# Wq and Wk on SP's queue behind the first context, and new orders of all queues, in a gated attention block

### Which function is being tuned?

```python
# _layernorm(x): (x - mean) / sqrt(var + 1e-5) along the last axis
query = einsum('bnc,dc->bnd', ctx, Wq) + bq          # D = 128, C = 256
key   = einsum('bnc,dc->bnd', ctx, Wk) + bk
attention = softmax(einsum('bnd,bmd->bnm', query, key), axis=-1)
x = x + tanh(g_xattn) * einsum('bln,bmn->blm', _layernorm(x), attention)
o = einsum('bln,nk->blk', _layernorm(x), weight) * scale
v = maximum(norm(o, axis=-1), 1e-7)
o = o * (tanh(v) / (v + 1e-7))
o = o * minimum(0.99 / maximum(norm(o, axis=-1), 1e-7), 1.0)
x = x + tanh(g_ffn) * o
```

### Which lines change?

SP issues the first context, then Wq, then Wk, and only then x; ScalarE no longer issues the two weights. The lists of SP, GpSimd, ScalarE, VectorE and TensorE are put into new orders. No call is added to or taken from the lists but the two loads. `load_wqk` is new:

```diff
 # SP
+            def load_wqk(i):
+                sp.dma_start(wqk_rows[:, i * C:(i + 1) * C], (wq, wk)[i]).then_inc(wqk_in, 16)
...
             load_ctx(0)
+            load_wqk(0)
+            load_wqk(1)
             load_x(0, 0)
...
             turn_p(0, 0)
-            load_x(1, 2)
             turn_p(0, 1)
             turn_p(0, 2)
             turn_p(0, 3)
+            turn_x(0, 2)
+            load_x(1, 2)
+            turn_x(0, 3)
             load_x(1, 3)
+            turn_p(1, 0)
             load_x(2, 0)
-            turn_x(0, 2)
             load_x(2, 1)
-            load_x(2, 2)
-            turn_x(0, 3)
-            load_x(2, 3)
-            turn_p(1, 0)
-            turn_x(1, 0)
             turn_p(1, 1)
             turn_p(1, 2)
             turn_p(1, 3)
+            turn_x(1, 0)
+            load_x(2, 2)
+            turn_x(1, 1)
             load_ctx(3)
-            turn_x(1, 1)
+            turn_x(1, 2)
...
 # ScalarE
-            act.dma_start(wqk_rows[:, 0:C], wq).then_inc(wqk_in, 16)
-            act.dma_start(wqk_rows[:, C:2 * C], wk).then_inc(wqk_in, 16)
             act.dma_start(b_q[:, :], bq.rearrange("(d a) -> d a", a=1)).then_inc(bias_in, 16)
...
 # VectorE
             moments_x(0, 0)
             copy_ct2(0, 1)
             stats_x(0, 1)
+            moments_x(0, 1)
             stats_x(0, 2)
-            moments_x(0, 1)
-            moments_x(0, 2)
             stats_x(0, 3)
             x_lo(0, 0)
+            moments_x(0, 2)
             weights_qk_lo()
...
 # TensorE
             energy(0, 1)
+            turn_ctx(2, 0)
             energy(0, 2)
+            turn_ctx(2, 1)
             energy(0, 3)
-            turn_ctx(2, 0)
             project(1, 0)
             project(1, 1)
-            turn_ctx(2, 1)
+            project(2, 0)
             energy(1, 0)
+            project(2, 1)
             energy(1, 1)
             energy(1, 2)
-            project(2, 0)
-            project(2, 1)
             energy(1, 3)
+            energy(2, 0)
             attend(0, 0)
+            energy(2, 1)
             attend(0, 1)
             turn_weights_max()
-            energy(2, 0)
-            energy(2, 1)
+            attend(0, 2)
             energy(2, 2)
-            attend(0, 2)
             attend(0, 3)
             energy(2, 3)
             attend(1, 0)
+            attend(1, 1)
             turn_ctx(3, 0)
-            attend(1, 1)
+            attend(1, 2)
             turn_ctx(3, 1)
             ffn(0, 0)
+            ffn(0, 1)
             project(3, 0)
+            attend(1, 3)
             project(3, 1)
-            ffn(0, 1)
-            attend(1, 2)
...
```

More of the change, by code:

```diff
@@ L226, in _ @@
             turn_p(1, 3)
+            turn_x(1, 0)
+            load_x(2, 2)
+            turn_x(1, 1)
             load_ctx(3)
-            turn_x(1, 1)
+            turn_x(1, 2)
+            turn_z(0, 0)
+            load_x(2, 3)
             load_x(3, 0)
+            turn_z(0, 1)
+            turn_x(1, 3)
             load_x(3, 1)
-            turn_z(0, 0)
-            turn_z(0, 1)
+            turn_x(2, 0)
             load_x(3, 2)
-            turn_x(1, 2)
+            turn_z(0, 2)
             turn_p(2, 0)
-            turn_x(1, 3)
+            turn_z(0, 3)
             turn_p(2, 1)
[L238 to L244, removed]
             load_x(3, 3)
             turn_z(1, 0)
+            turn_p(2, 2)
+            store(0, 0)
+            turn_p(2, 3)
+            turn_x(2, 1)
+            turn_z(1, 1)
             store(0, 1)
-            turn_z(1, 1)
             turn_x(2, 2)
-            store(0, 2)
             turn_x(2, 3)
             turn_z(1, 2)
+            store(0, 2)
             turn_p(3, 0)
@@ L256, in _ @@
             turn_p(3, 1)
+            turn_z(2, 0)
             turn_p(3, 2)
@@ L259, in _ @@
             store(0, 3)
-            turn_z(2, 0)
+            turn_x(3, 1)
+            turn_z(2, 1)
             store(1, 0)
             store(1, 1)
-            turn_x(3, 1)
             turn_x(3, 2)
-            turn_z(2, 1)
-            store(1, 2)
-            store(1, 3)
             turn_z(2, 2)
             turn_z(2, 3)
+            store(1, 2)
             turn_x(3, 3)
-            store(2, 0)
+            store(1, 3)
             turn_z(3, 0)
@@ L274, in _ @@
             turn_z(3, 2)
+            store(2, 0)
             store(2, 1)
@@ L363, in _ @@
             rstd_x(0, 3)
+            norm_x(0, 3)
             scale_weights(0)
@@ L368, in _ @@
             mean_x(1, 0)
-            mean_x(1, 1)
-            norm_x(0, 3)
             rstd_x(1, 0)
             norm_x(1, 0)
+            mean_x(1, 1)
+            mean_x(1, 2)
             rstd_x(1, 1)
             norm_x(1, 1)
-            mean_x(1, 2)
+            rstd_x(1, 2)
+            norm_x(1, 2)
             mean_x(1, 3)
-            rstd_x(1, 2)
+            mean_x(2, 0)
+            mean_x(2, 1)
             rstd_y(0, 0)
-            mean_x(2, 0)
             norm_z(0, 0)
-            mean_x(2, 1)
+            rstd_y(0, 1)
             rstd_x(1, 3)
-            norm_x(1, 2)
-            norm_x(1, 3)
-            rstd_y(0, 1)
             norm_z(0, 1)
             rstd_x(2, 0)
+            norm_x(1, 3)
             mean_x(2, 2)
@@ L392, in _ @@
             norm_z(0, 2)
+            norm_x(2, 1)
             rstd_y(0, 3)
+            norm_z(0, 3)
             mean_x(2, 3)
-            norm_z(0, 3)
             norm_o(0, 0)
-            norm_x(2, 1)
+            mean_x(3, 0)
             rstd_y(1, 0)
+            norm_z(1, 0)
             rstd_x(2, 2)
-            norm_z(1, 0)
-            mean_x(3, 0)
             rstd_y(1, 1)
+            mean_x(3, 1)
+            rstd_x(2, 3)
             norm_x(2, 2)
+            rstd_y(1, 2)
             norm_z(1, 1)
-            rstd_x(2, 3)
-            mean_x(3, 1)
+            norm_o(0, 1)
+            rstd_x(3, 0)
+            norm_z(1, 2)
             norm_x(2, 3)
-            norm_o(0, 1)
-            rstd_y(1, 2)
-            norm_z(1, 2)
+            rstd_x(3, 1)
+            norm_x(3, 0)
+            rstd_y(1, 3)
             mean_x(3, 2)
-            rstd_y(1, 3)
-            rstd_x(3, 0)
+            mean_x(3, 3)
             norm_z(1, 3)
-            mean_x(3, 3)
-            norm_x(3, 0)
-            rstd_x(3, 1)
+            norm_x(3, 1)
+            rstd_y(2, 0)
             rstd_x(3, 2)
-            norm_x(3, 1)
+            norm_z(2, 0)
             norm_o(1, 0)
[L421 to L424, removed]
             rstd_y(2, 1)
             norm_z(2, 1)
+            norm_x(3, 2)
+            rstd_x(3, 3)
             norm_x(3, 3)
+            norm_o(1, 1)
             rstd_y(2, 2)
+            rstd_y(2, 3)
             norm_z(2, 2)
-            norm_o(1, 1)
-            rstd_y(2, 3)
             norm_z(2, 3)
             rstd_y(3, 0)
+            norm_o(2, 0)
             norm_z(3, 0)
-            norm_o(2, 0)
             rstd_y(3, 1)
@@ L565, in _ @@
             copy_wqk()
+            x_hi(0, 0)
             weights_qk_hi()
-            x_hi(0, 0)
             copy_q(0, 0)
@@ L570, in _ @@
             copy_ct(1, 0)
-            gate_tanh()
             x_hi(0, 2)
             exp(0, 0)
+            turn_hi(2, 0)
+            row_factor(0, 0)
             exp(0, 1)
-            row_factor(0, 0)
+            exp(0, 2)
             p_hi(0, 0)
             row_factor(0, 1)
-            exp(0, 2)
+            turn_hi(2, 1)
             p_hi(0, 1)
-            turn_hi(2, 0)
             row_factor(0, 2)
+            copy_q(1, 0)
             exp(0, 3)
-            copy_q(1, 0)
             p_hi(0, 2)
             row_factor(0, 3)
-            turn_hi(2, 1)
             p_hi(0, 3)
             sum_x(1, 0)
[L589 to L592, removed]
             x_hi(0, 3)
             project_hi(2, 0)
+            exp(1, 0)
+            project_hi(2, 1)
+            sum_x(1, 1)
+            row_factor(1, 0)
+            p_hi(1, 0)
             exp(1, 1)
-            x_hi(1, 0)
-            row_factor(1, 0)
             exp(1, 2)
-            project_hi(2, 1)
             row_factor(1, 1)
-            p_hi(1, 0)
+            square_x(1, 0)
             exp(1, 3)
@@ L604, in _ @@
             sum_x(1, 2)
+            gate_tanh()
             row_factor(1, 2)
+            row_factor(1, 3)
             p_hi(1, 2)
-            row_factor(1, 3)
+            p_hi(1, 3)
+            square_x(1, 1)
+            x_hi(1, 0)
+            square_x(1, 2)
+            sum_x(1, 3)
+            sum_x(2, 0)
             x_hi(1, 1)
-            p_hi(1, 3)
-            sum_x(1, 3)
-            square_x(1, 2)
+            exp(2, 0)
+            sum_x(2, 1)
+            x_hi(1, 2)
             square_x(1, 3)
-            sum_x(2, 0)
@@ L614, in _ @@
-            sum_x(2, 1)
+            square_x(2, 0)
+            square_x(2, 1)
             weights_hi(0)
-            exp(2, 0)
+            exp(2, 1)
             z_hi(0, 0)
+            exp(2, 2)
             weights_hi(1)
-            exp(2, 1)
```

(261 more changed lines are left out.)

### Where does the old version spend its time?

The page is one execution under the profiler, slowest core; times in us unless marked ns, Lnnn a source line. Parts: engine busy times, 40 slices in busy tenths (PEclk is TensorE's granted clock), DMA queues, the critical chain, the costliest instruction groups (busy, mean ns, idle before and its releaser), DMA issues.

```text
span 128.2 us, 1986 instructions
## 1 busy us (share of the span) xinstructions
PE 118.5 (92%) x517; PEld 57.9 (45%) x517; DVE 103.3 (81%) x241; ACT 82.5 (64%) x206; POOL 79.4 (62%) x149
## 2 busy tenths in 40 slices
PE   6989998999999889999999999999999999999920
PEld 2444453564644445745544444444444444445400
DVE  0069889999999967997999799779999487491962
ACT  0453799899999958969968959917444323423330
POOL 2056879562059762689899789988876566215110
PEclk9999999999999999999999999999999999999995
DMA  2989999799999985898898969998996845772062
GB/s 55 337 235 376 337 229 228 155 211 167 278 229 208 242 245 88 124 199 167 152 212 213 236 151 196 130 240 203 278 175 202 154 92 128 151 215 84 16 229 82
DMA packets 58042, 24.51 MB, mean 191 GB/s; under 512 B 50864, under 2 KB 53424, under 8 KB 58032
## 3 DMA queue, kind: packets, MB, share of 16 engines
q1 hardware_dynamic: 57024, 23.99, 83.8%
q10 hardware_dynamic: 1008, 0.40, 1.4%
HBM read 7.87 MB, written 4.19 MB: 94 GB/s over the span
## 4 chain that ended last, share of the span: by engine, by line
PE 58%; DVE 14%; DMA 4%; ACT 4%; SPq 3%; issue 2%; POOL 1%; POOLq 0%; DVEq 0%
PE ffn_ps L1065 10%; PE ffn_ps L1067 10%; PE ffn_ps L1066 10%; PE pv_ps L1065 8%; PE pv_ps L1066 7%; PE pv_ps L1067 7%; DVE p_parts L746 5%; DMA xt<-x_parts 4%; SPq L181 3%; DVE neg_max L738 2%; DVE w_max L830 2%; ACT probs L475 2%; PE front_ps L1067 1%; PE front_ps L1065 1%; PE front_ps L1066 1%
## 5 line engine op out<-in xcount | busy, mean ns | idle before, releaser
L1065 PE MATMUL pv_ps<-pt,xt 128*128 128x512 f16 x64 | 24.3, 379 | 1.3 <-DMA pt<-p_parts 0.7
L1066 PE MATMUL pv_ps<-pt,xt 128*128 128x512 f16 x64 | 24.3, 379 | 0.0
L1067 PE MATMUL pv_ps<-pt,xt 128*128 128x512 f16 x64 | 24.3, 379 | 0.0
L1065 PE MATMUL ffn_ps<-w_hi,zt 128*128 128x512 f16 x60 | 22.8, 379 | 0.0
L1066 PE MATMUL ffn_ps<-w_hi,zt 128*128 128x512 f16 x60 | 22.7, 379 | 0.0
L1067 PE MATMUL ffn_ps<-w_lo,zt 128*128 128x512 f16 x60 | 22.7, 379 | 0.0
L527 ACT ACTIVATE wqk_full<-ffn_ps,f_unit 128x512 bf16<-128x512 f32 x15 | 10.2, 681 | 11.8 <-PE ffn_ps L1067 11.8
L520 ACT ACTIVATE z_parts<-zn 128x512 f16<-128x512 f32 x15 | 9.4, 626 | 12.9 <-POOL zn L342 12.9
L318 POOL TENSOR_SCALAR xn<-x_rows,x_nm,x_rstd 128x512 f32<-128x512 f32 x16 | 13.8, 861 | 4.6 <-DVE x_parts L759 3.9
L342 POOL TENSOR_SCALAR zn<-y_rows,y_nm,y_rstd 128x512 f32<-128x512 f32 x16 | 15.3, 954 | 1.7 <-issue 1.5
L785 DVE TENSOR_TENSOR z_parts<-zn,z_parts 128x512 f16<-128x512 f32 x15 | 11.1, 748 | 3.5 <-ACT z_parts L520 3.3
(11 more groups left out here) (130 smaller groups left out, 233.6 us busy)
## 6 DMA issues: line engine op xcount, KB each, us to landing
x_rows<-in_x SPq DMA_DIRECT2D x16, 256.0 KB, 4.8
out<-y_rows SPq DMA_DIRECT2D x15, 256.0 KB, 2.3
ctx_rows<-in_ctx SPq DMA_DIRECT2D x4, 512.0 KB, 6.7
ws_rows<-in_L_ffn_weight SPq DMA_DIRECT2D x1, 1024.0 KB, 11.5
scale_all<-in_L_ffn_scale SPq DMA_DIRECT2D x1, 256.0 KB, 11.6
xt<-x_parts SPq DMA_TRANSPOSE x16, 3.7
pt<-p_parts SPq DMA_TRANSPOSE x16, 3.2
zt<-z_parts SPq DMA_TRANSPOSE x15, 3.2
```

Of the source, the lines that this page charges most:

```text
L1065: pe.matmul(dst, lhs_hi, rhs_hi, start=start, stop=False)
L1066: pe.matmul(dst, lhs_lo, rhs_hi, start=False, stop=False)
L1067: return pe.matmul(dst, lhs_hi, rhs_lo, start=False, stop=stop)
```

### How fast was the old version?

| | before |
|---|---|
| measured, median of 3 | 130.44 us |
| profiled execution, its own time | 130.24 us |
| its span in the trace | 128.2 us |
| TensorE (PE) busy | 118.5 us, 92% |
| VectorE (DVE) busy | 103.3 us, 81% |
| ScalarE (ACT) busy | 82.5 us, 64% |
| GpSimd (POOL) busy | 79.4 us, 62% |

### What happened to the run time?

Run time went up by 3.0%.

The changed kernel takes 134.72 us (134.30 to 135.08), against 130.66 us for the kernel before in the same rounds: 1.0305 times as long, with a 95% interval of 1.0257 to 1.0354. The profiled execution has a span of 132.7 us, 4.5 us more than before. It is slower by some 4 us, where 129.4 us had been forecast. The ratios leave out slow executions, those over 1.5% above the fastest of their kernel, while the medians include them (150.33 us with the loads alone, 132.76 and 132.88 us with the small loads later).

What follows compares the result with a forecast made beforehand. TensorE was taken to bound the kernel, busy 118.5 of 128.2 us. The terms summed as 130.4 - 0.6 - 1.0 + 0.5 = 129.3 us; the prediction was 129.4 us, range 128.4 to 131.2 us.

Steps and rivals of the forecast that it cites:

- the orders help: Across TensorE's product stream: new orders win back at most the waits in the middle, 2.4 us, with no matmul removed.
- a wait to be filled: TensorE's wait ahead of a batch-1 energy product, filled by project(2,0) now standing before energy(1,0): 0.6 us won.
- two transposes: TensorE's waits for transposed attention and transposed x, issued with fewer loads among them: 1.0 us of 0.7 + 0.6 won.
- new waits: Small waits likely because VectorE is busy 81% of the span and every batch's order is new: 0.5 us lost.
- moving Wq and Wk costs little: At the start, on SP's queue: the projections need the first context anyway, two issues precede x; no term in the sum.
- the way to a slower kernel: x lands about 0.9 us later, VectorE's in-order statistics delay the first projection, filled waits reappear; slower by over 0.5%: chance 0.24.
- the worst case: Whole kernel at 131.3 us if x is late by two issues, delaying the first projection, and filled waits reappear elsewhere.

### Why was the prediction wrong?

**The main cause.** Moving Wq and Wk to SP's queue left four small loads (two biases and two gates, 128 pieces of 4 bytes each) at the head of ScalarE's queue, issued ahead of Wk and the first x blocks. From 5 to 8 us SP's queue moved 0.33 MB instead of 0.72 MB. With those small loads issued only after Wk had landed, and the weights still on SP's queue, SP's queue moved 1.01 MB in that window, and the kernel took 0.9989 times the time of before (0.9953 to 1.0025) instead of 1.0305 times.

**How it reaches the end.** x lands 3.1 us late, VectorE takes its statistics first and makes its copy of the transposed context behind them, and the first projection, which needs that copy, starts at 11.21 us instead of 8.13 us. TensorE, idle for 2.27 us before that because Wk is late and it cannot transpose the weights, then runs at a granted clock of 0.50, so the projection takes 5.60 us instead of 3.67 us. With the new orders kept and the weights back on ScalarE's queue the first energy product starts at 13.74 us; with late weights but TensorE kept at work at 15.93 us; in the changed kernel at 17.75 us. So 2.2 us are lateness and 1.8 us the clock, 4.0 us together, close to the 4.3 us between the spans of the first and the last of the three (128.4 and 132.7 us). The measured ratios of the three, 0.9958, 1.0096 and 1.0305, split it as 1.8 us and 2.7 us. TensorE has little slack behind that point, so nothing gives it back: its waits from 18 us on come to 1.0 us in the changed kernel.

**Right in sign, half in size: the orders help.** The forecast counted 0.6 us for a wait to be filled, 1.0 us for two transposes, and took off 0.5 us for new waits, a gain of 1.1 us. With the weights back on ScalarE's queue and all new orders kept the kernel took 0.9958 times the time of before (0.9929 to 0.9988), a gain of about 0.55 us (0.2 to 0.9 us). The wait ahead of the batch-1 energies and that for transposed attention went; that for transposed x stayed at 0.5 us, the wait for the second context grew from 0.3 to 0.8 us, and one of 0.7 us for a split query and key came in: 1.2 us of new waits, where half a microsecond had been put.

**Wrong: "moving Wq and Wk costs little".** This is the step that failed. The sum of the forecast has no term for the move; with the two loads moved and every order left as before, the kernel took 2.8% longer, some 3.7 us. It reasoned that the bytes ahead of the first x block stay the same. Bytes were not what set the landing: it was the small loads issued ahead on the other queue. The forecast looked at what left ScalarE's queue and not at what then came first on it.

**Half right: the way to a slower kernel.** The forecast named the path, a late x handed on by VectorE's order to the first projection. With the loads alone moved TensorE waited 2.0 us for VectorE's copy of the context and 0.7 us for Wk (the ratio was 1.028, 1.0231 to 1.0328). With the copy put ahead of the statistics in the changed kernel the ratio fell from 1.0305 to 1.0118 (1.0063 to 1.0174). But x was sized at 0.9 us late, for the two issues. That is about what they cost when the small loads are issued later (7.73 against 6.54 us, 1.2 us); with the small loads ahead x was 3.1 us late, and the fall of the clock was not counted at all. Hence 131.3 us as the worst case, where 134.72 us was measured.

**The queues and the clock.** Before the change, from 5 to 8 us, with packets on the DMA engines for 90% of the time, the two queues moved 391 packets each, although a packet of one was mostly 4 bytes and of the other 1 or 2 KB. The Trainium skill, page "DMA: Bandwidth & Descriptors", section "Queues, rings and completion order", states that each DMA engine takes turns between the queues that have work, packet by packet, which fits these counts if its packet is the profile's. After the change the counts are 248 and 217, but the engines are busy for only 37% of the window, so taking turns on a busy engine is not what holds SP's queue there.

With the small loads later, Wk on SP's queue landed 4.4 us after its issue, against 4.7 us on ScalarE's queue before: the choice of queue by itself cost it nothing. The Trainium skill, same page, under "Issuing engines are not separate DMA queues", says that issuing from several engines saves only the time of issuing, and these two times agree.

In the changed kernel the granted clock was 0.50 behind the idle stretch, and it was 1.00 throughout where ten products of a tile of zeros filled that stretch and six more stood behind it. The Trainium skill, page "TensorE: Matmul & The Clock Gate", section "What's actually happening", states that the array runs at half its clock unless activity releases it, and the two rows agree.

**What stays open.** Why both queues slow down: 465 packets passed from 5 to 8 us after the change against 782 before, with the engines mostly idle. Small packets running beside SP's queue are not enough for it: in the kernel with the small loads later, 461 packets of ScalarE's queue passed from 10 to 13 us while SP's queue moved 1.05 MB at 349 GB/s in all. By then SP had issued all its loads of the start. In the changed kernel it was still issuing them in the slow stretch, and more slowly: its issues of the first four x blocks and the next two contexts ended at 7.25 us, against 5.42 us with the small loads later. Whether slow issuing is the cause or follows from full queues is not shown. Which of the four small loads, biases or gates, does this was not tried.

### What carries over to other kernels?

When a load is moved to another queue, read the queue that it leaves: what stood behind it now starts earlier, beside everything else, and here a few hundred packets of 4 bytes cost more than the 256 KB of weights that were moved. Put such loads behind the first operands, as far back as their first reader allows (here 0.3 us of waiting for a bias was the price). In the first microseconds also look for an in-order engine that handles a load nobody urgently needs ahead of a copy that TensorE waits for, and for a longer wait of TensorE count also the slower products that can follow it: here 5.60 us instead of 3.67 us for eight.

### What was not expected of the hardware?

- Packets of 4 bytes that hardly load the DMA engines (3.4% of their time from 5 to 8 us) went with a fall of the whole traffic from 250 to 111 GB/s near the start, and with none (349 GB/s) from 10 to 13 us in the kernel that issues them later.
- An idle stretch of 2.27 us on TensorE was followed by a granted clock of 0.50 from 9 to 15 us, while 1.83 us idle ahead of the projection, in the kernel with the small loads later, left it at 1.00.
- The landing of Wk moved between executions of kernels that issue the same loads in the same order at the start: the turn of the weights began at 7.70, 7.93, 8.55 and 8.73 us in four of them.
